# Order of VectorE's level sums, of the first block's row pieces, and of the first FFN gate in a one-core transformer block

## What was changed

In the side steps VectorE adds levels 1 and 2 before the queries' low part, not after it. The row pieces at 6 to 9 and at 11 and 12 steps after step 46 come one step later; the statistics' aggregation stays at 10, where it now follows the last of the row statistics. The four turning side steps are 59 to 62 and not 58 to 61, and GpSimd's second inverse deviation is at step 57. At the end of attention, TensorE computes the first gate before the transposes of tiles 4 to 7, and the context product of the last step comes after both weight transposes.

```diff
-SIDE.update({SIDE_AT + 12 + t: ("turn", t) for t in range(TB)})
+SIDE.update({SIDE_AT + 13 + t: ("turn", t) for t in range(TB)})
@@ TensorE
-            transposes(8 * (NP - 1) + 4, 4)
-            transposes(8 * (NP - 1) + 5, 5)
@@ TensorE, batch()
+                    if first and i == 0:
+                        pe.wait_ge(exp_done, 8 * (NP - 1) + 6)
                     up_or_gate(b, i, 0)
                     if first and i == 0:
+                        transposes(8 * (NP - 1) + 4, 4)
+                        transposes(8 * (NP - 1) + 5, 5)
+                        values(NP - 2, 0, bank(6))
                         transposes(8 * (NP - 1) + 6, 6)
-                        transposes(8 * (NP - 1) + 7, 7)
-                        values(NP - 2, 0, bank(6))
                     if first and i + 1 < FT:
                         turn_weights(i + 1, 0)
                         if i == 0:
-                            for j in range(TB):
-                                attend(NP - 1, 1, j)
+                            transposes(8 * (NP - 1) + 7, 7)
                         if 0 <= i - 1 - PROJECT_AT < TB:
                             pe.wait_ge(y_done, TB + i - PROJECT_AT)
                         turn_weights(i + 1, 1)
+                    if first and i == 0:
+                        for j in range(TB):
+                            attend(NP - 1, 1, j)
                     up_or_gate(b, i, 1)
@@ GpSimd
-                if n == SIDE_AT + 10:
+                if n == SIDE_AT + 11:
                     inverse_deviation(1)
@@ VectorE, side_rows()
-                elif at in (6, 7):
-                    for t in range(2 * at - 12, 2 * at - 10):
+                elif at in (7, 8):
+                    for t in range(2 * at - 14, 2 * at - 12):
                         add_shifted_row(t)
-                elif at in (8, 9):
-                    if at == 8:
+                elif at in (9, 10):
+                    if at == 9:
                         dve.wait_ge(x1_done, TB)
                         dve.memset(m["fence2"][:, :], 0.0)
-                    for t in range(2 * at - 16, 2 * at - 14):
+                    for t in range(2 * at - 18, 2 * at - 16):
                         x1_row_moments(0, t)
-                elif at == 10:
-                    aggregate("st2", "mv2", ln_a_stat, ln_a_var, 2 * TB)
-                elif at in (11, 12):
+                    if at == 10:
+                        aggregate("st2", "mv2", ln_a_stat, ln_a_var, 2 * TB)
+                elif at in (12, 13):
                     dve.wait_ge(ln_a_inv, 2)
-                    for t in range(2 * at - 22, 2 * at - 20):
+                    for t in range(2 * at - 24, 2 * at - 22):
                         make_xn_row(0, t)
@@ VectorE, step(), tau == 4
                         compare(n, u)
+                        if side_of(n):
+                            for i in ADDS_AT[4]:
+                                add_level(n, u, i)
                         if not last:
                             queries_lo(2 * n + 2, 0, 1 - u)
-                    for i in ADDS_AT.get(tau, ()):
+                    for i in () if tau == 4 and side_of(n) else ADDS_AT.get(tau, ()):
                         add_level(n, u, i)
```

## What the kernel has to compute

```python
def nf4_quant_dequant(w):
    flat = w.reshape(-1, 64)
    absmax = jnp.max(jnp.abs(flat), axis=1, keepdims=True)
    normalized = flat / jnp.where(absmax == 0, 1.0, absmax)
    idx = jnp.searchsorted(bounds, normalized)      # 15 bounds between 16 levels
    return (NF4_CODE[idx] * absmax).reshape(w.shape)

def attention(h):
    q = ((h @ Wq_c.T + bq_c) @ Wq_up.T + bq_up)      # 32 heads of 128 + 64
    kv = h @ Wkv_c.T + bkv_c                         # 64 + 64, shared by the heads
    k_nope, v = split(kv[..., :64] @ Wkv_up.T + bkv_up)
    k = concat(k_nope, kv[..., 64:])
    attn = softmax(q @ k.T / sqrt(192))
    return (attn @ v) summed over heads @ Wo.T + bo

def ffn(x):
    return (silu(x @ dq1.T) * (x @ dq2.T)) @ dq3.T   # width 1376

x = x + layernorm(attention(layernorm(x)))
x = x + layernorm(ffn(layernorm(x)))
```

## Baseline

| what | value |
|---|---|
| median of three runs | 1522.73 us (1521.86 to 1523.04) |
| profiled execution, its own time | 1523.08 us |
| span of that execution | 1521.2 us |
| TensorE busy | 1492.6 us (98%), 7572 products |
| VectorE busy | 1182.1 us (78%) |
| ScalarE busy | 861.7 us (57%) |
| GpSimd busy | 455.8 us (30%) |
| granted TensorE clock | 0.997 |
| chain that ended last | TensorE 91%, VectorE 4%, others 1% or less |

### Profiler output for the unedited kernel

The page is one execution under the profiler, slowest core; times in us unless marked ns, Lnnn a source line. Parts: engine busy times, 40 slices in busy tenths (PEclk is TensorE's granted clock), DMA queues, the critical chain, the costliest instruction groups (busy, mean ns, idle before and its releaser), DMA issues.

```text
span 1521.2 us, 28047 instructions
## 1 busy us (share of the span) xinstructions
PE 1492.6 (98%) x7572; PEld 1086.0 (71%) x7572; DVE 1182.1 (78%) x3008; ACT 861.7 (57%) x1954; POOL 455.8 (30%) x584
## 2 busy tenths in 40 slices
PE   7989999999999999999999999999999999999997
PEld 6867676676766766767666666766668888878886
DVE  6678998998999989989999999998966643444413
ACT  4567676676676766767767666776752432222212
POOL 0034443443444434434444444544420000000000
PEclk9999999999999999999999999999999999999999
DMA  8733323223223232232324233232132210010000
GB/s 278 272 100 83 83 66 96 69 69 96 66 80 84 66 85 79 70 95 66 86 79 128 71 86 91 73 87 80 53 99 84 70 55 1 1 55 0 28 0 28
DMA packets 109961, 120.08 MB, mean 79 GB/s; under 512 B 36944, under 2 KB 79824, under 8 KB 109904
## 3 DMA queue, kind: packets, MB, share of 16 engines
q1 hardware_dynamic: 109616, 118.58, 27.5%
q10 hardware_dynamic: 288, 0.79, 0.1%
HBM read 97.30 MB, written 21.95 MB: 78 GB/s over the span
## 4 chain that ended last, share of the span: by engine, by line
PE 91%; DVE 4%; DMA 1%; ACT 1%; issue 1%; SPq 1%; DVEq 0%
PE banks L431 16%; PE banks L433 15%; PE banks L432 15%; PE banks L534 15%; PE banks L520 13%; PE banks L543 4%; PE banks L509 2%; PE banks L512 2%; PE banks L513 2%; PE banks L511 2%; PE banks L510 2%; DVE negmax L1342 1%; DVE w_pos L1081 1%; DMA x_all<-x_dram 1%; PE banks L555 1%; PE banks L565 1%
## 5 line engine op out<-in xcount | busy, mean ns | idle before, releaser
L836 ACT ACTIVATE prob_t<-banks 128x512 f32<-128x512 f32 x512 | 305.5, 597 | 202.9 <-PE banks L520 202.7
L880 ACT ACTIVATE prob<-banks,negmax 128x512 f32<-128x512 f32 x512 | 352.7, 689 | 91.2 <-DVE negmax L1342 55.5
L1342 DVE TENSOR_REDUCE negmax<-banks 128x1 f32<-128x512 f32 x512 | 349.0, 686 | 53.6 <-PE banks L433 49.4
L964 POOL TENSOR_TENSOR w_neg<-below,w_neg 128x256 f32<-128x256 f32 x384 | 320.0, 833 | 131.3 <-DVE w_pos L1081 101.7
L520 PE MATMUL banks<-ident,prob 128*128 128x128 f32 x2048 | 306.6, 272 | 5.6 <-ACT prob_t L836 5.6
L520 PEld LDWEIGHTS banks<-ident,prob 128*128 128x128 f32 x2048 | 253.7, 140 | 76.0 <-ACT prob L880 10.5
L431 PE MATMUL banks<-kv_lo,qe_hi 128*128 (+1 forms) x512 | 252.4, 493 | 1.1 <-DVE qe_lo L1030 1.1
L534 PE MATMUL banks<-prob_t,c_now 128*64 128x512 f32 x1024 | 233.8, 598 | 1.3 <-DVE osum L1202 1.2
L433 PE MATMUL banks<-kv_hi,qe_hi 128*128 (+1 forms) x512 | 200.9, 392 | 0.0
L432 PE MATMUL banks<-kv_hi,qe_lo 128*128 (+1 forms) x512 | 200.6, 392 | 0.0
L964 POOL TENSOR_TENSOR w_neg<-below,minus 128x256 f32<-128x256 f32 x64 | 47.3, 739 | 505.7 <-DVE above L1071 505.7
(11 more groups left out here) (144 smaller groups left out, 2204.8 us busy)
## 6 DMA issues: line engine op xcount, KB each, us to landing
m_now<-m_rows SPq DMA_DIRECT2D x64, 512.0 KB, 3.5
inv_sum<-inv_row SPq DMA_DIRECT2D x128, 128.0 KB, 3.0
m_rows<-m_st SPq DMA_DIRECT2D x16, 512.0 KB, 4.3
w_in<-w_ffn_dram SPq DMA_DIRECT2D x64, 128.0 KB, 2.9
c_now<-c_rows SPq DMA_DIRECT2D x64, 128.0 KB, 4.0
dq<-w_out SPq DMA_DIRECT2D x64, 128.0 KB, 2.6
dq_in<-dq SPq DMA_DIRECT2D x22, 256.0 KB, 2.8
wn_in<-wq_nope_dram SPq DMA_DIRECT2D x16, 256.0 KB, 4.0
```

What stands on the lines that cost most here:

```text
L836: act.activation(m["prob_t"][:, u, s, :, t * P:(t + 1) * P], bank(4 + tau % 2).rearrange("p (j q) -> p j q", j=TB), ACT.Copy).then_inc(pro ...
L880: act.activation(m["prob"][:, tau, :], bank(tau % 4), ACT.Exp, bias=m["negmax"][:, tau:tau + 1], accum_out=m["rowsum"][:, u, tau:tau + 1]) ...
L964: pool.tensor_tensor(m["w_neg"][:, :], m["below"][:, i, :], m["minus1"][:, :] if i == 0 else m["w_neg"][:, :], ALU.add).then_inc(pool_step, 1)
L1342: dve.tensor_reduce(m["negmax"][:, tau:tau + 1], bank(tau % 4), AX_X, ALU.max, negate=True).then_inc(max_done, 1)
```

## Forecast, written ahead of the run

TensorE, busy 98% of the span, was taken to bound the kernel, so only its idle time could be won. The terms, 2.8 + 0.4 + 0.8 + 0.7 = 4.7 us, gave 1518.0 us, range 1516.0 to 1520.6.

## Measured

About level: a run takes 0.44% less time than it did.

| | before | after |
|---|---|---|
| median | 1521.86 us (1519.74 to 1523.04, 7 runs) | 1514.36 us (1513.66 to 1519.23, 7 runs) |
| ratio | | 0.9956, 95% interval 0.9945 to 0.9967 |
| span of the profiled execution | 1521.2 us | 1512.5 us |

The kernel is faster by 0.44%, which is 6.7 us of 1521.86; the interval reaches from 5.0 to 8.4 us. The two medians lie 7.5 us apart.

What follows compares the result with a forecast made beforehand.

Steps and rivals of the forecast that it cites:

- TensorE bounds the kernel, and only its idle time can be won: Where the change acts, TensorE is busy 98% of the span; other engines' savings count only where they end its idle time.
- The sums fit into VectorE's idle time, so the maximum comes some 0.8 us sooner: In 11 side steps, the 0.88 us sums fit VectorE's 1.19 us idle; maximum, exponential and evacuation come some 0.8 us sooner.
- 0.4 us in each of seven row and weight steps, 2.8 us: TensorE's late transposes at the start of the next step cost 0.4 us in each row and weight step: 2.8 us.
- 0.1 us in each of four turning steps, 0.4 us: In turning steps VectorE has one more split ahead, so sums find less idle time: 0.1 us each, 0.4 us.
- The row pieces leave the third weight step, 0.8 us: Side step 6 took 0.85 us more than the one before; 0.8 us expected back, later steps without side product holding them.
- The first gate covers both waits, 0.7 us: At attention's end, the gate covers waits of 0.15 and 0.77 us: 0.9 less 0.2 for the last context product, 0.7 us.
- The low part 0.88 us later might stop TensorE: Rival: TensorE waits 0.4 us for the queries' low part in each of 11 steps, 1527 us; chance of slower 0.03.

## Afterwards

### Why the prediction had the right cause and too small a size

**What moved the time.** The kernel became 6.7 us faster (ratio 0.9956, 0.9945 to 0.9967). The main cause is the order of VectorE's work in the 11 side steps, the attention steps in which TensorE also makes a product for the rows or weights of the first FFN block (seven project a row tile or turn weights, four turn normalised rows). With the two sums alone moved ahead of the queries' low part, the stretch from step 46 to step 63 fell from 285.22 to 280.38 us, 4.84 us of the 6.45 us by which the traces differ in the changed parts. The row pieces alone gave 0.84 us, on top of the sums 0.68 us (5.52 less 4.84); the gate ahead of the transposes gave 0.97 us.

**TensorE bounds the kernel, and only its idle time can be won.** The first half held, and the second holds for true waits, not for the idle time that the profile prints. TensorE stayed at 98% busy, and every term that paid was a wait of TensorE that ended sooner. But the idle time that the profile shows was too small a measure: from step 46 to step 63 TensorE's idle time by the modelled ends of its products fell from 4.16 to 0.22 us, by 3.94 us, while the stretch became 5.52 us shorter. The Trainium skill, in Perfetto Trace Analysis, section Identifying the Most-Contended Engine, says that the busy share of matmuls judges headroom poorly since they are pipelined; this trace agrees: the other 1.58 us of the gain came off the busy time itself, 281.06 us before and 279.48 us after for the same 1467 products.

**The sums fit into VectorE's idle time, so the maximum comes some 0.8 us sooner.** The mechanism held, but the sums fitted less well: before the low part VectorE had idled 1.19 us in a row step and 0.83 us in a turning step, and the sums, 0.88 us long behind it, took 1.32 us ahead of it. In row step 48 the maximum of tile 5 came 3.64 us after the queries' first product before (862.01 to 865.65) and 2.92 us after it now (858.86 to 861.78): 0.72 us sooner, not 0.8. In turning step 60 it came 0.35 us sooner (3.30 us, not 3.65). That the length of the sums is the cause, and not the place of the low part, was shown by leaving the order as it was and cutting the two sums to one column: the stretch took 280.06 us, not 285.22. The Trainium skill, in TensorE: Matmul & The Clock Gate, section Architectural detail: the array is 16× 32×32, not 1× 128×128, says that VectorE's queue is strictly first in, first out; by that rule a maximum whose scores are ready still stands behind sums that only GpSimd, off the critical path, waits for. The traces agree: in row step 48 of the kernel before the scores were made by 864.13 us (the modelled end of their last product), and yet the maximum started at 865.65, behind the low part and the sums.

**0.4 us in each of seven row and weight steps, 2.8 us.** Somewhat small: with the sums alone these steps gained 3.29 us, 0.42 to 0.47 us in most, 0.35 us in the second weight step and 0.71 us in the first, which also carries an aggregation of row moments on VectorE (whether that is why was not tested).

**0.1 us in each of four turning steps, 0.4 us.** This is the step that failed. They gained 1.47 us, 0.37 us each, 16.9 us down to 16.54. The argument was that VectorE has one more split ahead there, so that the sums find less idle time. They do, but what that leaves is far more than 0.1 us: the sums took 1.32 us where VectorE had idled 0.83, pushed the low part back by 0.45 us, and still brought the maximum 0.35 us sooner, and the step shortened by 0.37 us. The weight steps have such a split too, and the forecast gave them 0.4 us; the second of them, with 0.83 us of idle time as well, gained 0.35 us. That there was a wait to win, the trace of the kernel before had shown: the transposes after such a step were as late (0.26 us, weight load 0.66 us) as after a row step. It could also be had from the periods: a step with no side product took 16.00 us, the four transposes put the next score product back by 0.44 us (from the start of the value product to that of the second product of the next score tile 1.53 us, and 1.09 us in a step without them), and the turning step took 16.90 us, so 0.46 us of it was wait. Now, at 16.54 us, 0.1 us of it is left.

**The row pieces leave the third weight step, 0.8 us.** Right: that step, freed of VectorE's two pieces of the layer norm's rows, fell from 17.76 to 16.89 us by the pieces alone, and the later steps without a side product stayed between 16.00 and 16.14 us when they took the pieces. The terms overlap a little: the sums alone brought this step to 17.34 us, both changes to 16.58 us, which is 1.18 us and not the 1.29 us of the two.

**The first gate covers both waits, 0.7 us.** Right in kind: at the end of attention the gate now stands ahead of two groups of transposes that TensorE had waited 0.15 and 0.77 us for. The term was 0.97 us in size; a wait of 0.25 us stands before the last context product, close to the 0.2 us allowed for it, and the FFN behind took as long as before (391.63 against 391.59 us).

**The low part 0.88 us later might stop TensorE.** It did not. In turning step 60 it came 0.45 us later against the queries' first product (2.64 us, not 2.19), in row step 48 0.08 us later (2.26, not 2.18), and no wait for it appeared.

**The rest of the miss.** The terms came to 6.45 us where 4.7 us were forecast; of the 1.75 us between them the turning steps are 1.07, the row and weight steps 0.49 and the gate 0.27 us, the row pieces took 0.12 us off, and 0.04 us lie elsewhere. From the 1522.73 us known then, 6.45 us less gives 1516.3 us, inside the range. Of the remaining 1.9 us to 1514.36 us, 0.9 us is the time of the kernel before itself, 1521.86 us over seven runs. The last 1.0 us is no term of the sum, and is of the size of the spread between runs, which goes with the clock: of the kernel before, six runs at a mean granted clock of 0.999 took 1520.2 to 1520.9 us and five runs at 0.994 took 1525.7 to 1527.2 us. The three runs of the kernel after at 0.999 took 1513.7 to 1514.4 us, by their means 6.4 us below those of before at the same clock, which agrees with the 6.45 us of the traces.

### What to carry to other kernels

Where an in-order engine waits for another one and then does work that nothing critical waits for ahead of work on the critical path, move that work into the wait, and size the gain in every step that shows the same late start, whatever its side work is. Price it by the period of a step against an undisturbed period plus the extra product, not by the idle time of a pipelined engine, which here showed 3.94 of 5.52 us. Read the length of the moved work again in its new place, as the two sums went from 0.88 to 1.32 us. And put runs of one mean clock beside each other before reading a difference of one or two microseconds out of medians.

### What the runs showed of the hardware

Much of the run-to-run spread of this one-core program goes with the granted clock, which in two of the six traces fell for some microseconds near the start. Two executions whose code is the same there, the kernels with the sums moved and with the sums cut short, differ in the stretch from 92 to 100 us. In the 8 us ahead of it TensorE idled 1.25 us in the one and 1.15 us in the other at a clock of 1.00 in both, and yet the granted clock stayed at 1.00 in the first:

```profile
92.00:100.00 8.00, 6.18 (x36) 4.90 (x36) 7.27 (x17) 6.71 (x17) 6.37 (x8) 1.00 0.08 14
```

and 0.57 in the second (21 products and not 36). The full clock is 2.4 GHz and the lower level 1.2 GHz, so most of that stretch ran at the lower one. Over 19 runs of the kernel before, the mean clock of a run went from 0.994 to 0.999 and its time from 1527.2 down to 1520.2 us. In the dip at 36 to 40 us of the kernel before, TensorE had been idle for 1.09 of the 4 us ahead of it; in the kernel after it had been idle for 1.41 of them, and the clock stayed at 1.00. What decides whether such idle time costs clock, these runs do not show. The Trainium skill, in TensorE: Matmul & The Clock Gate, section What's actually happening, says that the onset of the full clock varies from run to run of the same kernel. No run here shows that: in all six traces the granted clock is 1.00 in the first work of TensorE, from 8 to 12 us, and what varied is a later fall.
